# Patch stage, attention opening and softmax sums of a small vision tower on one core

## The diff under test

- Patch stage: the first 16 level-0 gathers go ahead of the phi norm steps; levels 1 and 2 are spread by one matmul over a stacked tile `z` of 128 partitions for each two images (4 in all) before level 0 is there; level 0 then adds 8 matmuls in two halves. All but one quarter of the copies go from DVE to ACT. The shared keys of the attention and their copies move into this stage, between the halves, with 8 and 26 `keep_busy` around them. DVE takes the statistics here. `vt` is no longer cleared by POOL but loaded (2.5 MB more on SP's list); scaling phi moves to POOL in the attention stage.
- Attention opening: the statistics are known; the last image's products are interleaved with the scores of chunk 0; the wait for the class tokens' turned weights moves into the first `values`.
- Softmax sums: `turn_sums`, `widen`, `spread` and the class tokens' sum matmul go. After the first `negmax` of a chunk DVE runs `normalise`: a `stream_shuffle` that copies row 16 of a quadrant to its 32 partitions, a reciprocal of 128 x 257 and a product of 128 x 257. POOL copies the class column.
- The norms of two later stages issue their 16 `keep_busy` in four parts with waits between.

```diff
+        if not moments_known:
...
+        keep_busy(k, pe, bank, 5)
+        if not moments_known:
+            pe.wait_ge(self.stats, 5)
+            keep_busy(k, pe, bank, 3)
+            pe.wait_ge(self.moments, 5)
+            keep_busy(k, pe, bank, 4)
+        pe.wait_ge(self.veps, 1)
+        keep_busy(k, pe, bank, 4)
         for t in range(NT):
-            pe.wait_ge(src_ready, t + 1)
+            pe.wait_ge(self.normed, t + 1)
...
+                for j in range(G_TOK):
+                    pool.indirect_dma_start(g0[:, 0, j, :], None, a["x0"],
+                                            bass.IndirectOffsetOnAxis(ap=idx0[:, j:j + 1], axis=0)
+                                            ).then_inc(got0a, 16)
...
                 phi.rnorms(pool)
-                for j in range(32):
...
+                    pool.indirect_dma_start(g0[:, 1, j, :], None, a["x0"],
...
+                def turn0(j, pairs):
+                    for p in pairs:
+                        for b in (2 * p, 2 * p + 1):
+                            mm = pe.transpose(ps[0:48, turn_bank(j, p), b * P:(b + 1) * P], g0b[:, j, b, :], k.ident[:, :])
+                        mm.then_inc(tr0, 1)
+                def embed0(j, p):
+                    pe.matmul(ps[0:E_TOK, embed_bank(j, p), p * 2 * P:(p + 1) * 2 * P], w0[:, :],
+                              x0t[:, j, p * 2 * P:(p + 1) * 2 * P], start=True, stop=True).then_inc(ym0, 1)
+                def add0(j, p):
+                    for q in range(2):
+                        b = 2 * p + q
+                        mm = pe.matmul(ps[:, h_bank(j, p), q * D:(q + 1) * D], y0t[:, j, b * P:(b + 1) * P],
+                                       wf[:, 0, :], start=False, stop=q == 1)
+                    mm.then_inc(hm, 1)
...
-                for t in range(TAIL):
...
+                phi.spread(pe, 0)
+                for j in range(JT):
+                    for p in range(PAIRS_):
+                        pe.matmul(ps[:, h_bank(j, p), 0:2 * D], up[:, j * P:(j + 1) * P],
+                                  z[:, 2 * p:2 * p + 2, :].rearrange("q b d -> q (b d)"), start=True, stop=False)
+                pe.wait_ge(by0, 1)
+                pe.wait_ge(phi.wide_r, 2)
+                turn0(0, range(PAIRS_))
+                pe.wait_ge(xt0a, 1)
+                for p in range(PAIRS_):
+                    embed0(0, p)
+                pe.wait_ge(yr0a, 1)
+                for p in range(PAIRS_):
+                    add0(0, p)
...
+                keep_busy(k, pe, 0, 8)
+                pe.wait_ge(k.s_attn_w, 16 * N_ATTN_W)
+                pe.wait_ge(yr0a, 1)
+                shared_keys(k, pe, ksc_m, v3_m)
+                keep_busy(k, pe, 0, FILL_TOK)
+                pe.wait_ge(by0, 2)
+                pe.wait_ge(ksc_r, HC)
+                pe.wait_ge(v3_r, 1)
+                turn0(1, range(PAIRS_))
+                pe.wait_ge(xt0a, 2)
+                embed0(1, 0)
+                pe.wait_ge(xt0v, 1)
+                embed0(1, 1)
+                pe.wait_ge(yr0a, 2)
+                add0(1, 0)
+                pe.wait_ge(yr0v, 1)
+                add0(1, 1)
...
+                act.wait_ge(got0a, 16 * G_TOK)
+                act.activation(g0b[:, 0, :, :].rearrange("p b (g c) -> p b g c", c=3),
+                               g0[:, 0, :, :].rearrange("p g (b c) -> p b g c", b=B), ACT.Copy).then_inc(by0, 1)
+                phi.diagonals(act)
+                phi.copy_factor(act, 0)
...
+                act.activation(x0t[:, 0, :], ps[0:48, 0, :], ACT.Copy).then_inc(xt0a, 1)
...
+                act.activation(y0t[:, 0, :], ps[0:E_TOK, 2, :], ACT.Identity, bias=tb[:, 0:1]).then_inc(yr0a, 1)
+                for p in range(PAIRS_):
+                    copy_h(0, p)
+                act.wait_ge(k.s_attn_w, 16 * N_ATTN_W)
+                copy_shared_keys(k, act, ksc_m, v3_m, ksc_r, v3_r)
...
+                act.wait_ge(got0b, 16 * G_TOK)
+                act.activation(g0b[:, 1, :, :].rearrange("p b (g c) -> p b g c", c=3),
+                               g0[:, 1, :, :].rearrange("p g (b c) -> p b g c", b=B), ACT.Copy).then_inc(by0, 1)
+                act.wait_ge(tr0, 3)
+                act.activation(x0t[:, 1, 0:2 * P], ps[0:48, turn_bank(1, 0), 0:2 * P], ACT.Copy).then_inc(xt0a, 1)
+                act.wait_ge(ym0, 3)
+                act.activation(y0t[:, 1, 0:2 * P], ps[0:E_TOK, embed_bank(1, 0), 0:2 * P], ACT.Identity,
+                               bias=tb[:, 0:1]).then_inc(yr0a, 1)
+                copy_h(1, 0)
...
-                phi.scale(dve)
...
+                dve.wait_ge(tr0, 4)
+                dve.tensor_copy(x0t[:, 1, 2 * P:4 * P], ps[0:48, turn_bank(1, 1), 2 * P:4 * P]).then_inc(xt0v, 1)
+                dve.wait_ge(ym0, 4)
+                dve.tensor_scalar(y0t[:, 1, 2 * P:4 * P], ps[0:E_TOK, embed_bank(1, 1), 2 * P:4 * P], tb[:, 0:1], None,
+                                  ALU.add).then_inc(yr0v, 1)
+                dve.wait_ge(hm, 4)
+                dve.tensor_copy(k.h[:, 2 * JT + 1:3 * JT + 2:JT, :],
+                                ps[:, h_bank(1, 1), 0:2 * D].rearrange("q (b d) -> q b d", b=2)).then_inc(hrv, 1)
+                dve.wait_ge(hrv, 1)
+                for t in (2 * JT + 1, 3 * JT + 1):
+                    dve.bn_stats(k.stats[:, t, :], k.h[:, t, :]).then_inc(stats, 1)
...
+                for t in range(NT):
+                    dve.bn_aggr(k.mv[:, t, :], k.stats[:, t, :]).then_inc(moments, 1)
+FILL_TOK = 26
...
+        (k.one_row[:, :], "one_row"), (k.sct[:, :, :], "sct"), (k.vt[:, :, :], "vt0"))]
...
+def shared_keys(k, pe, ksc_m, v3_m):
+    for c in range(HC):
+        for d in range(DC):
+            mm = pe.matmul(k.ps[:, 1 + c // 2 * 4, c % 2 * 256:c % 2 * 256 + SC], k.wk[:, d, c * P:(c + 1) * P],
+                           k.sct[:, d, :], start=d == 0, stop=d == DC - 1)
+        mm.then_inc(ksc_m, 1)
+    for d in range(DC):
+        mm = pe.matmul(k.ps[0:99, 5, 256:256 + D], k.sct[:, d, 97:SC], k.wv[:, d, :],
+                       start=d == 0, stop=d == DC - 1)
+    mm.then_inc(v3_m, 1)
...
+def copy_shared_keys(k, act, ksc_m, v3_m, ksc_r, v3_r):
+    act.wait_ge(ksc_m, HC)
+    act.wait_ge(v3_m, 1)
+    for c in range(HC):
+        src = k.ps[:, 1 + c // 2 * 4, c % 2 * 256:c % 2 * 256 + SC]
+        act.activation(k.kt[:, c, :, L:NK], bc(src, 1, B), ACT.Identity, bias=k.one_row[:, 0:1]).then_inc(ksc_r, 1)
+    act.activation(k.vt[0:99, 3 * B, :].rearrange("p (h v) -> p h v", v=VW)[:, :, 0:DH],
+                   k.ps[0:99, 5, 256:256 + D].rearrange("p (h v) -> p h v", v=DH), ACT.Copy).then_inc(v3_r, 1)
...
-                pool.memset(vt[:, :, :], 0.0).then_inc(zero, 1)
+                norm.gpsimd(pool)
...
+                pool.wait_ge(k_r, 1)
+                scale_phi(k, pool)
+                def class_out(n):
+                    pool.wait_ge(ot_r, n + 1)
+                    pool.tensor_copy(otc[:, n % HC, QUAD * (n // HC):QUAD * (n // HC) + 1],
+                                     ot[:, n // HC % 2, n % HC, NP_:L]).then_inc(otc_r, 1)
...
-                def turn_sums(n):
...
-                def spread(n):
...
                 def project(b):
                     pe.wait_ge(ot_r, HC * (b + 1))
+                    pe.wait_ge(qa_r, min(HC * (b + 1) + 1, CHUNKS))
...
+                def cls_project():
+                    pe.wait_ge(otc_r, CHUNKS)
+                    for c in range(HC):
+                        mm = pe.matmul(ps[:, 5, 0:D], otc[:, c, :], k.wp[:, c, :], start=c == 0, stop=c == HC - 1)
+                    mm.then_inc(proj_c, 1)
+                LAST = B - 1
+                pe.wait_ge(zero, 2)
+                pe.wait_ge(q_r, HC * LAST)
+                pe.wait_ge(k_r, HC * LAST)
+                scores(0, 0)
+                q_product(LAST, 0, 2)
+                q_product(LAST, 1, 3)
+                scores(0, 1)
+                q_product(LAST, 2, 4)
+                k_product(LAST, 0, 5)
+                scores(0, 2)
+                pe.wait_ge(q_r, HC * LAST + 2)
+                k_product(LAST, 1, 2)
+                k_product(LAST, 2, 3)
+                scores(0, 3)
+                pe.wait_ge(q_r, HC * B)
+                v_product(LAST, 4)
+                pe.wait_ge(k_r, HC * LAST + 1)
+                v2_product(LAST, 5)
                 pe.wait_ge(qc_r, 1)
+                pe.wait_ge(k_r, HC * B)
+                pe.wait_ge(v_r, LAST)
                 for c in range(HC):
                     for b in range(B):
                         mm = pe.matmul(ps[QUAD * b:QUAD * (b + 1), 6, 0:NK], qc[:, c, b, :], kt[:, c, b, :],
                                        start=c == 0, stop=c == HC - 1)
                 mm.then_inc(sc_m, 1)
...
+                pe.wait_ge(v2_r, LAST)
+                max_rows(0)
+                pe.wait_ge(v_r, B)
+                pe.wait_ge(v2_r, B)
+                keep_busy(k, pe, 2, 3)
...
-                keep_busy(k, pe, 2, 4)
-                pe.wait_ge(pct_r, 2)
```

(72 more changed lines are left out.)

343 lines of the change are left out of this document (117 added, 226 removed).

## The program it belongs to

```
# patch stage, three levels: patches of 1, 2, 4 pixels in Hilbert order
t_i = patches_i[:, idx_i].reshape(B, n_i, 16*p*p*3) @ W_i.T + b_i
tokens = concat([t_0, interp(t_1, 256), interp(t_2, 256)], -1) @ Wf.T + bf
h = concat([cls_tok, tokens], 1)
# attention: 257 own keys and 196 keys of sc_token, the same for every image
q = LN(h) @ Wq ; k, v = concat([LN(h), sc_token]) @ Wk, Wv
h = h + softmax(q k^T / 4) v @ Wproj + b
# next stage divides phi by its column norms
phi = phi / ||phi|| * scale
```

## Where the time went without the edit

| what | us |
|---|---|
| median of 3 runs | 858.36 |
| the profiled execution's own time | 859.04 |
| its span | 857.4 |
| PE busy | 743.1 (87%) |
| DVE, ACT, POOL busy | 285.0, 218.3, 141.4 |
| mean granted TensorE clock | 0.915 of full |

### Profiler output for the unedited kernel

How to read it: one execution, slowest core, us unless ns; L and a number is a source line. 1 busy time by engine, 2 the same in 40 slices (tenths; PEclk the granted TensorE clock), 3 DMA queues, 4 the chain that set the end, 5 groups by cost and what they waited for, 6 DMA issues and landing times. The chain is left out here.

```text
span 857.4 us, 11952 instructions
## 1 busy us (share of the span) xinstructions
PE 743.1 (87%) x4352; PEld 510.2 (60%) x4353; DVE 285.0 (33%) x605; ACT 218.3 (25%) x474; POOL 141.4 (16%) x194
## 2 busy tenths in 40 slices
PE   4509798999999989989999999998969989799970
PEld 4304594555555544438999999863445566377760
DVE  0001423444444248872233233204621243022221
ACT  2200221333343314334444444002410001022210
POOL 6760300011011003330000000000044211301113
PEclk9855699999999989999999999999868997799995
DMA  8700000000000003002988986005765732101102
GB/s 213 175 4 0 1 1 1 1 2 1 1 2 1 1 0 75 1 0 67 256 253 255 258 254 199 1 1 207 180 163 185 279 159 84 60 28 37 32 18 78
DMA packets 27909, 75.77 MB, mean 88 GB/s; under 512 B 7695, under 2 KB 17884, under 8 KB 26688
## 3 DMA queue, kind: packets, MB, share of 16 engines
q1 hardware_dynamic: 24912, 71.41, 28.3%
q0 software_dynamic: 2960, 3.84, 1.7%
HBM read 69.61 MB, written 5.63 MB: 88 GB/s over the span
## 5 line engine op out<-in xcount | busy, mean ns | idle before, releaser
L1243 PE MATMUL banks<-slots,soft_w 96*128 (+1 forms) x768 | 90.9, 275 | 1.6 <-PEq L996 1.6
L1243 PEld LDWEIGHTS banks<-slots,soft_w 96*128 96x128 f32 x768 | 89.8, 192 | 1.8 <-issue 1.8
L1303 DVE COPY eo<-banks 32x192 f32 x128 | 45.3, 354 | 106.6 <-PE banks L1254 103.6
L1289 ACT ACTIVATE hid<-banks,soft_b 128x128 f32<-128x128 f32 x192 | 55.5, 368 | 61.4 <-PE banks L1243 61.3
L759 DVE TENSOR_REDUCE nm<-banks 128x2 f32<-128x906 f32 x48 | 52.9, 1103 | 48.6 <-PE banks L557 48.6
L1254 PE MATMUL banks<-soft_w,hid 128*128 128x192 f32 x384 | 67.5, 326 | 0.0
L725 ACT ACTIVATE pt<-banks 128x1024 f32<-128x1024 f32 (+1 forms) x48 | 49.1, 1023 | 66.1 <-PE banks L583 66.1
L1254 PEld LDWEIGHTS banks<-soft_w,hid 128*128 128x128 f32 x384 | 61.7, 190 | 0.0
L82 PE MATMUL banks<-dense 128*128 128x512 bf16 x165 | 44.1, 419 | 9.5 <-PEq L2151 8.8
L557 PE MATMUL banks<-kt,qt 32*128 32x453 f32 x192 | 49.4, 590 | 3.1 <-DVE nm L759 1.7
L583 PE MATMUL banks<-qa,kt 32*128 32x256 f32 (+1 forms) x384 | 51.8, 386 | 0.0
(11 more groups left out here) (261 smaller groups left out, 1019.5 us busy)
## 6 DMA issues: line engine op xcount, KB each, us to landing
soft_w<-in_sw SPq DMA_DIRECT2D x64, 576.0 KB, 5.5
hy_band<-in_hband SPq DMA_DIRECT2D x6, 1540.0 KB, 7.5
switch_wi<-in_wi SPq DMA_DIRECT2D x1, 4608.0 KB, 25.2
switch_wo<-in_wo SPq DMA_DIRECT2D x1, 4608.0 KB, 16.4
hy_x_spread<-x_rows SPq DMA_DIRECT2D x24, 128.5 KB, 5.2
dwc_spread<-dispatch_cls SPq DMA_DIRECT2D x1, 1536.0 KB, 9.2
sorted_x<-zeros SPq DMA_DIRECT2D x16, 96.0 KB
tile_x<-sorted_x SPq DMA_DIRECT2D x15, 96.0 KB, 1.9
```

Of the source, the lines that this page charges most:

```text
L1243: mm = pe.matmul(ps[:, 2 * (r % 2) + j // 3, (j % 3) * P:(j % 3 + 1) * P], k.w1[r][:, d, j * P:(j + 1) * P], rhs, start=d == 0, stop=d == ...
L1289: ins = act.activation(hid[:, r % 2, j, :], ps[:, 2 * (r % 2) + j // 3, (j % 3) * P:(j % 3 + 1) * P], ACT.Gelu, bias=k.b1[:, ds(i * R + r, ...
L1303: dve.tensor_copy(eo[SL * r:SL * (r + 1), b, ds(i, 1), :].rearrange("p e d -> p (e d)"), ps[SL * b:SL * (b + 1), 4 + r, 0:D]).then_inc(eo_ ...
```

## Timing with the edit

The kernel now needs 2.9% less time.

The changed kernel takes 834.53 us (median of 4, 832.15 to 837.61) against 859.73 (4, 856.07 to 864.34): ratio 0.9706, 95% interval 0.9646 to 0.9766. Its profiled execution took 833.39 us of its own time, with a span of 831.6 against 857.4. First the page's totals and its clock row in 40 slices: beside DVE's 300.2 us (285.0 before) stand PE's 714.1 (743.1), and the clock row no longer has the low stretch in its slices 3 to 5 (5, 5, 6 before, about 43 to 107 us).

The account below looks back on a forecast made before the run. It took PE's low-clock matmul chain, POOL's gather pace and the loop's PE-DVE ring as bounds; -23.0 - 3.7 - 7.4 + 10.3 - 0.8 + 0.3 - 2.2 = -26.5 from 859.04 gave 832.5, forecast 832, range 820 to 842.

Parts of the forecast that it names:

- Patch stage: Gathers to attention's start: fill ends at 64.0, tail at 70.0, attention starts at 71.4 instead of 94.43, -23.0 us.
- same pace: Patch stage: all 42 gathers stay on one queue at the old pace, 1.24 us an issue; phi steps end near 38.6.
- Opening: Attention's start to first q product: statistics and memsets leave the path, 7.6 us against 11.35, -3.7.
- Last image: Last image to the loop: products run inside chunk 0's score rounds, 14.3 us against 21.70, -7.4.
- three score rounds at 2.23: Last image: chunk 0's score rounds take 2.23 us each, with q and k products of 0.95 each inside.
- Loop: Attention chunks: normalise delays the second maximum by 1.51 us; 12.66 us a chunk against 11.63, +10.3 over ten.
- Rival A: Normalise in the loop: reciprocal takes eight cycles a column, 0.55 us more in each of 11 uses, 838; chance 0.16.
- C: Rival, loop: the reciprocal streams like a copy, the loop gains 2 instead of losing 10, 820; chance 0.08.
- B: Rival, patch stage and opening: PE stays at 1.2 GHz between the halves and in the opening, +10, 842; chance 0.10.
- D: Rival, loop: PE idles about 1.5 us per chunk, clock falls to 1.2 GHz; all chunks slow give 930; chance 0.03.
- End: Attention's end: project ends near 301.1, then class projection replaces part of the 7.48 us until 305.08, -2.2.
- 3.5 of project: Attention's end: 3.5 us of project, before 1.2 of class projection, 0.1 and 0.35.

Follow-up runs that it names:

- e3: Changed kernel with `vt` cleared by DVE in the patch stage instead of loaded (2.5 MB off SP's list); 830.23 us, ratio 0.9676.
- e8: Changed kernel with the last image's products ahead of chunk 0's scores again, 12 filling matmuls between the scores; 843.68 us, ratio 0.9838.
- e1: Changed kernel without DVE's reciprocal in normalise, outputs multiplied by the shuffled sums, so not the reference's; 819.26 us, ratio 0.9528.
- e2: Changed kernel with the reciprocal cut into 64, 136 and 57 columns, behind three maxima of a chunk; 822.5 us, ratio 0.9561.
- e5: Changed kernel with both the reciprocal in three parts and `vt` cleared by DVE instead of loaded; 817.93 us, ratio 0.9542.
- e6: Changed kernel with three-part reciprocal, `vt` cleared by DVE and a fill of 8 `keep_busy` instead of 26; 814.51 us, ratio 0.9494.
- e7: Changed kernel with three-part reciprocal, `vt` cleared by DVE and a fill of 0 `keep_busy` instead of 26; 817.32 us, ratio 0.9522.

## Afterwards

### Why the prediction was right, and where its steps were off

**Patch stage: mechanism right, 5.1 us too good.** The tail from the fill's end to attention's start came as forecast (7.4 forecast, 7.38 measured), and so did the fill itself (5.7, 5.78). The mis-sized term is the time at which the first half's rows are there. The prediction hid the `vt` load by "11 us" because its reader is late, and left the gathers at the "same pace". POOL issues them at the same pace (0.94 and 0.30), but the last two of the first half land 8.6 us after their issue, where in e3, without the load, the same two take 2.8. The ACT copy, which stands ahead of the diagonals, starts at 43.56; forecast was an end of the diagonals at 42, measured are 46.6. e3 takes the load away and gets 41.54. Two smaller terms offset each other: the interpolation ran at the high clock at once (2.74 against 3.9), and the eight `keep_busy` behind the adds at the low one in part (3.14 against 1.8). The spread was priced at 0.87 a matmul "at the low clock" and took 0.89 (3.57/4), but that reason was wrong: in the kernel before the same four took 3.73 us at a granted clock of 1.00. Its timeline, and its busy time around them:

```profile
24.03 3.73 PE L926 MATMUL banks<-phi_diag,ones 128*96 128x512 f32 x4
```

```profile
22.00:26.00 4.00, 4.00 (x23) 2.74 (x22) 0.54 (x2) 1.09 (x4) 3.09 (x4) 1.00 1.03 295
```

**Opening: right**, 7.00 against 7.6.

**Last image: 2 us too good.** The step "three score rounds at 2.23" took the ring between PE and DVE for the bound, and let the products at 0.95 each vanish inside it. But two products go into a round, 1.93 us, and with 0.96 of scores that is 2.89: PE sets it, as e8's 2.24 without them shows.

**Loop: right.** 12.66 us a chunk forecast, 12.56 measured; shuffle 0.44 and product 0.43 us against 0.42 each, and the reciprocal as this group of DVE has it, against 1650 ns:

```profile
L848 DVE RECIPROCAL rinv<-sums 128x257 f32<-128x257 f32 x12 | 21.2, 1766 | 0.4
```

Rival A falls by that row and C by e1, which is what C would have looked like. B (low clock between the halves and in the opening) fell in the main: 0.91 from 43.56 to 76.56, and 0.70 in the opening, where only the `keep_busy` ran low, as forecast. D fell: 1.00 through the whole loop.

**End: right in size, -2.3 against -2.2, but it hung on the clock.** The step "3.5 of project" took 3.86 us at a stretch of 0.73; in e8 the same 12 instructions, behind the same 3.23 us of idle, took 2.22 and the whole end 4.57.

**Behind the attention: not forecast.** The stages there have the same code in all kernels of this study, but for the norms' waits, which only the kernel before lacks. Their length (the span less the start of the soft stage) is 551.28 before and 546.57 after, and in e1, e2, e3, e5, e6, e7, e8: 550.35, 550.8, 549.97, 550.3, 551.1, 550.0, 545.8. So the changed kernel's code took from 545.8 to 551.1 there in eight profiled executions, six of them within 1.2 us of 551.1 and so close to the 551.28 before; the 4.7 us are not shown to belong to the change, and the norms' waits, forecast at nothing, show no effect. Most of the 4.7 us arose in the Hyena stage, 120.0 us before and 116.5 after, but 119.4, 119.9 and 118.1 in e1, e2 and e3. Its clock shows it. The stretch of 6 us that lies 60 us behind the same point of that stage, before:

```profile
643.34:649.34 6.00, 6.00 (x22) 2.67 (x18) 0.94 (x3) 0.00 (x0) 4.09 (x2) 0.50 0.00 0
```

and after:

```profile
620.99:626.99 6.00, 6.00 (x40) 3.11 (x36) 1.37 (x4) 0.00 (x0) 5.92 (x4) 1.00 0.31 79
```

The same PE time holds 22 matmuls at 0.50 and 40 at 1.00. Why the clock fell there in one execution and not in the other stays open; the changed kernel's runs alone spread over 5.5 us. By this the forecast of 832 was right for the changed places only to 5 us, and the rest of the match is chance.

### What to carry to other kernels

Work moved to an engine that is 36% busy is free only if each piece fits the gap it is put in: price it against the gap between two operations that another engine waits for, and cut it to gaps before giving it up (e2 keeps all the work and loses none of the time). A load whose reader is late is not free either, if it keeps the queues full while something on the path is fetched. And a fill that keeps the clock up should end when the data comes: 8, 26 and 0 matmuls gave an attention start of 68.6, 71.1 and 70.9 us here, and e6, with this, the cut reciprocal and the clearing by DVE, is 2.4% below the changed kernel by medians (814.51 against 834.53).

### What the runs showed of the hardware

- A reciprocal of 128 partitions in fp32 took 348 ns for 32 columns, 553 for 64, 985 for 136 and 1766 for 257: about 6 ns a column, where the product took 430 ns for all 257 (136.99).
- An indirect gather landed about 7 us after its issue beside bulk transfers (e3, issued from 10 to 30 us: 7.1; changed kernel, the two issued from 34 to 37: 8.6) and 2.4 us after it once they had ended (e3, from 43 to 60 us); the issues kept their pace of 0.94 us and 0.30 between.
- Clearing 128x4992 fp32 took 4.22 us on DVE in e3, at 2.78, and 4.26 on POOL.
- Idle time of PE and the granted clock did not go together in one way: behind 3.20 us (e7) the clock was 0.50, behind 1.47 us (e6) 1.00. Behind 3.23 us at the attention's end the same 12 matmuls took 3.86 us in the changed kernel and 2.22 in e8. The kernel before, whose PE fell idle at 34 us, stood at 0.50 from 36 on; in the changed kernel, behind 11.77 us without a matmul, the interpolation at 50.17 still ran at the high level (2.74 us for 8 of 384 columns, with 1.00 granted in every stretch read from 35 to 56 us).
- The spread's matmuls (ones by diagonals, 512 columns, fp32) took 0.9 us each at 1.00 granted, while L1040's, also 512 columns in fp32, took 0.44 (7.89 for 18). What in the form makes the difference was not tried.
